# A second, separate order for the first and last four samples in a four-layer kernel, and the load of x in seven pieces

**Profiler page.** How to read it: one execution, slowest core, us unless ns; L and a number is a source line. 1 busy time by engine, 2 the same in 40 slices (tenths; PEclk the granted TensorE clock), 3 DMA queues, 4 the chain that set the end, 5 groups by cost and what they waited for, 6 DMA issues and landing times.

```text
span 523.4 us, 11417 instructions
## 1 busy us (share of the span) xinstructions
PE 460.6 (88%) x3750; PEld 375.2 (72%) x3750; DVE 447.7 (86%) x1374; ACT 408.3 (78%) x1482; POOL 353.1 (67%) x447
## 2 busy tenths in 40 slices
PE   2355788888888889999999999999999998989897
PEld 1333566666666667788888888888888876779796
DVE  3998899999999999999999999999999995453213
ACT  2123788888888889999999999999999988866452
POOL 2656688888888888888888888888888852130000
PEclk9956899999999999999999999999999999999999
DMA  7220000000001110011111111111110012124642
GB/s 201 70 71 6 7 6 7 6 6 7 7 5 47 48 46 6 2 46 47 47 46 52 48 45 48 46 46 48 47 48 16 22 41 83 40 67 135 203 130 72
DMA packets 37340, 25.78 MB, mean 49 GB/s; under 512 B 3585, under 2 KB 32929, under 8 KB 37153
## 3 DMA queue, kind: packets, MB, share of 16 engines
q1 hardware_dynamic: 36416, 23.19, 15.5%
q10 hardware_dynamic: 864, 1.87, 1.1%
HBM read 22.95 MB, written 2.10 MB: 48 GB/s over the span
## 4 chain that ended last, share of the span: by engine, by line
PE 47%; DVE 43%; ACT 4%; DMA 2%; issue 2%; POOL 1%; SPq 0%; DVEq 0%; POOLq 0%
PE psum L751 5%; PE psum L1004 4%; PE psum L1024 4%; PE psum L787 4%; DVE p L1122 3%; DVE idxf L1191 3%; DVE psum L1213 3%; DVE psum L1230 3%; DVE o L1272 3%; DVE o L1248 3%; DVE p L1170 3%; DVE nmx L1325 2%; PE psum L1011 2%; DVE sum L1194 2%; PE psum L992 2%
## 5 line engine op out<-in xcount | busy, mean ns | idle before, releaser
L493 POOL TENSOR_TENSOR prod_qk<-qkv 128x1024 f32<-128x1024 f32 x32 | 66.3, 2072 | 4.0 <-ACT qkv L633 4.0
L483 POOL TENSOR_TENSOR prod_qk<-qkv 128x1024 f32<-128x1024 f32 x29 | 60.3, 2080 | 0.9 <-ACT qkv L633 0.9
L678 ACT ACTIVATE p<-psum,nmx 128x128 f32<-128x128 f32 x128 | 45.4, 382 | 0.0
L672 ACT ACTIVATE p<-psum,nmx 128x128 f32<-128x128 f32 x128 | 44.3, 356 | 1.3 <-DVE nmx L1325 1.2
L1325 DVE TENSOR_REDUCE nmx<-psum 128x8 f32<-128x1024 f32 x32 | 38.8, 1214 | 6.2 <-PE psum L755 6.1
L470 POOL TENSOR_TENSOR rn<-ssm,minus_half 128x1 f32<-128x1 f32 x32 | 17.6, 551 | 36.4 <-DVE ssm L1259 36.4
L856 PE MATMUL psum<-pack_b,ctx_ring 128*128 128x512 f32 x64 | 36.6, 654 | 5.6 <-ACT p L672 5.4
L411 POOL TENSOR_TENSOR rstd<-var,minus_half 128x4 f32<-128x4 f32 x38 | 38.8, 1021 | 3.0
L751 PEld LDWEIGHTS psum<-kT,qT 64*128 64x128 f32 x512 | 31.1, 187 | 13.2 <-ACT qT L610 13.2
L1213 DVE TENSOR_REDUCE psum<-prod_qk 128x128 f32<-128x1024 f32 x32 | 38.9, 1214 | 0.0
L751 PE MATMUL psum<-kT,qT 64*128 64x128 f32 x512 | 37.2, 285 | 1.9 <-ACT qT L610 1.9
(11 more groups left out here) (245 smaller groups left out, 1637.2 us busy)
## 6 DMA issues: line engine op xcount, KB each, us to landing
w1s<-in_W SPq DMA_DIRECT2D x32, 256.0 KB, 2.8
w2s<-in_W SPq DMA_DIRECT2D x32, 256.0 KB, 3.2
ctx_ring<-in_ctxT SPq DMA_DIRECT2D x32, 64.0 KB, 1.8
out<-o_out SPq DMA_DIRECT2D x16, 128.0 KB, 1.8
x_all<-in_x SPq DMA_DIRECT2D x4, 448.0 KB, 5.4
pack_b<-in_pack_b ACTq DMA_DIRECT2D x1, 1025.0 KB, 5.5
pack_a<-in_pack_a ACTq DMA_DIRECT2D x1, 279.5 KB, 3.2
bufT<-in_biases ACTq DMA_DIRECT2D x1, 192.0 KB, 4.3
```

The source lines that it names most:

```text
L483: nc.gpsimd.tensor_tensor(pqk, qv, kv, ALU.mult)
L493: nc.gpsimd.tensor_tensor(pqk, qv, kv, ALU.mult).then_inc(S["qka"], 1)
L678: last = nc.scalar.activation(p1[:, 1, c, :], PB["s1_1"][:, c * P:(c + 1) * P], ACT.Exp, bias=nmx1[:, k % 2, 4 + c:5 + c], accum_out=sm1[: ...
```

**Old kernel.**

- median of 3 runs: 525.55 us (524.19 to 527.04)
- profiled execution: 525.24 us, span 523.4 us
- instructions: 11417
- PE busy: 460.6 us (88%)
- DVE busy: 447.7 us (86%)
- ACT busy: 408.3 us (78%)
- POOL busy: 353.1 us (67%)
- chain that ended last: PE 47%, DVE 43%, ACT 4%, DMA 2%, issue 2%

**Reference program.**

```python
x = x + tanh(g_xattn[0]) * L0_xattn(ctx, ctx, layernorm(x))  # q,k,v = 128->128; per token 16x16 scores over heads
x = x + tanh(g_ffn[0])   * L0_ffn(layernorm(x))              # x @ W.T + gated low-rank path (top 1 of ranks 1,2,4,8)
x = x + tanh(g_xattn[1]) * L1_xattn(layernorm(x), ctx, mask) # layernorm, 8 heads of 64, softmax over 128 context rows
x = x + tanh(g_ffn[1])   * L1_moe(layernorm(x))              # top 2 of 8 experts, 128->512->128, 20 slots per sample and expert
# L1_moe
probs = softmax(x @ Wr + br); topk_p, topk_e = top_k(probs, 2)
pos = rank of a token within its expert; keep = pos < cap     # cap = 20
h = relu(buf @ W1[e] + b1[e]); y = h @ W2[e] + b2[e]
out = sum over the 2 experts of y[slot] * p * keep
```

**Modification.** Most sample pieces now stand up to three times in their engine's `step`: once with `EARLY` lags for samples 0 to 3, once with `LAG` for the middle ones, once with `LATE` lags for the last four. `LAG`, `BANK` (the PSUM bank of each product) and the order of the pieces within `step` are new on every engine. No piece changes its engine, its tile or its operation. Waits are written out as needed by the new order; `var` and `nmean` get two buffers. x comes in seven pieces, and sample 1 is loaded by itself as the third DMA. Setup pieces keep their work and move in the order. Which pieces have a semaphore changes by a few.

```diff
-X_CHUNKS = ((0, 1), (1, 4), (4, 11), (11, 18), (18, 25), (25, 32))
+X_CHUNKS = ((0, 1), (1, 2), (2, 4), (4, 11), (11, 18), (18, 25), (25, 32))
 LAG = {
...
-    "su_sim": 2, "su_proj": 1, "su_scale": 1, "su_fold": 2, "su_bias2": 2, "su_late": 4, "su_wo1": 5, "ctx_in": 10,
-    "st_a": 0, "st_f": 4, "st_q": 5, "st_r": 7, "aggr": 1, "ln": 3, "xn_a": 1, "xn_f": 4, "xn_q": 5, "xn_r": 7,
...
-    "e3w": 62, "e3h0": 44, "e3h0c": 45, "e3h1": 44, "e3h1c": 45, "e3h2": 43, "e3h2c": 44, "e3h3": 43, "e3h3c": 44,
-    "e3y": 44, "e3yc": 51, "rc0": 24, "c0t": 29, "c0ys": 29, "c0m": 30, "c0f": 31, "c0o": 41, "rc1": 30, "c1t": 37,
...
+    "su_sim": 12, "su_proj": 12, "su_scale": 12, "su_fold": 13, "su_bias2": 13, "su_late": 15, "su_wo1": 11,
+    "ctx_in": 1, "st_a": 10, "st_f": 14, "st_q": 15, "st_r": 17, "aggr": 11, "ln": 17, "xn_a": 9, "xn_f": 12,
...
+    "e2h1": 44, "e2h1c": 43, "e2h2": 44, "e2h2c": 43, "e2h3": 45, "e2h3c": 44, "e2y": 45, "e2yc": 47, "e3w": 65,
+    "e3h0": 65, "e3h0c": 59, "e3h1": 65, "e3h1c": 59, "e3h2": 65, "e3h2c": 59, "e3h3": 65, "e3h3c": 59, "e3y": 66,
...
 }
+HEAD, TAIL = 4, 4
+EARLY = {
+    "st_a": 9, "st_f": 14, "st_q": 15, "st_r": 17, "aggr": 11, "ln": 17, "xn_a": 9, "xn_f": 12, "xn_q": 13,
...
+}
+
+LATE = {
+    "st_a": 10, "st_f": 14, "st_q": 15, "st_r": 17, "aggr": 11, "ln": 17, "xn_a": 9, "xn_f": 12, "xn_r": 15,
...
+}
+def live(t, piece, lag=LAG):
+    lo, hi = FIRST.get(piece, 0), COUNT.get(piece, B)
+    if lag is EARLY:
+        hi = HEAD
+    elif lag is LATE:
+        lo = hi - TAIL
+    else:
+        lo = HEAD if piece in EARLY else lo
+        hi = hi - TAIL if piece in LATE else hi
+    return lo <= t - lag[piece] < hi
...
-        var = sb("var", [P, 4])
-        nmean = sb("nmean", [P, 4])
+        var = sb("var", [P, 2, 4])
+        nmean = sb("nmean", [P, 2, 4])
...
             load_x(0)
             load_ctx(0)
+            load_x(1)
             sp.dma_start(gates[:, 0:2], a["g_xattn"].partition_broadcast(P)).then_inc(d_gate, 16)
             sp.dma_start(gates[:, 2:4], a["g_ffn"].partition_broadcast(P)).then_inc(d_gate, 16)
-            load_x(1)
-            load_ctx(1)
...
+            load_ctx(1)
+            load_x(2)
```

The order within `step` is rewritten in the same way on each of the engines; one example, on GpSimd:

```diff
-                if live(t, "o0n"):
-                    k = t - LAG["o0n"]
-                    done(pool, "o0a", k)
+                if live(t, "o0n", EARLY):
+                    k = t - EARLY["o0n"]
+                    pool.wait_ge(S["rs0"], signalled("rs0", k))
+                    pool.wait_ge(S["o0b"], signalled("o0b", k))
                     nc.gpsimd.tensor_tensor(o0n[:, k % 2, :].rearrange("p (h d) -> p h d", h=H0),
...
```

More of the change, by code:

```diff
@@ new lines, in step @@
+                if live(t, "dwTc", EARLY):
+                    k = t - EARLY["dwTc"]
+                    act.wait_ge(S["dwT"], signalled("dwT", k))
+                    nc.scalar.copy(dwT[0:NR, k % 2, :], PB["dwT"][0:NR, 0:P]).then_inc(S["dwTc"], 1)
+                if live(t, "dwTc"):
+                    k = t - LAG["dwTc"]
+                    act.wait_ge(S["dwT"], signalled("dwT", k))
+                    nc.scalar.copy(dwT[0:NR, k % 2, :], PB["dwT"][0:NR, 0:P]).then_inc(S["dwTc"], 1)
+                if live(t, "p0", LATE):
+                    k = t - LATE["p0"]
+                    act.wait_ge(S["nmx"], signalled("nmx", k))
+                    for c in range(4):
+                        last = nc.scalar.activation(p1[:, 0, c, :], PB["s1_0"][:, c * P:(c + 1) * P], ACT.Exp,
+                                                    bias=nmx1[:, k % 2, 0 + c:1 + c], accum_out=sm1[:, 0 + c:1 + c])
+                    last.then_inc(S["p0"], 1)
@@ new lines, in step @@
+                if live(t, "bufc"):
+                    k = t - LAG["bufc"]
+                    act.wait_ge(S["disp_mm"], signalled("disp_mm", k))
+                    nc.scalar.copy(bufT[:, :, (k % HELD) * CAP:(k % HELD + 1) * CAP], PB["disp_mm"][:, 0:ES].rearrange("p (e s) -> p e s", e=E)).then_inc(S["bufc"], 1)
+                if live(t, "p1"):
+                    k = t - LAG["p1"]
+                    for c in range(4):
+                        last = nc.scalar.activation(p1[:, 1, c, :], PB["s1_1"][:, c * P:(c + 1) * P], ACT.Exp,
+                                                    bias=nmx1[:, k % 2, 4 + c:5 + c], accum_out=sm1[:, 4 + c:5 + c])
+                    last.then_inc(S["p1"], 1)
@@ new lines, in step @@
+                if live(t, "p1", EARLY):
+                    k = t - EARLY["p1"]
+                    for c in range(4):
+                        last = nc.scalar.activation(p1[:, 1, c, :], PB["s1_1"][:, c * P:(c + 1) * P], ACT.Exp,
+                                                    bias=nmx1[:, k % 2, 4 + c:5 + c], accum_out=sm1[:, 4 + c:5 + c])
+                    last.then_inc(S["p1"], 1)
+                if live(t, "vc"):
+                    k = t - LAG["vc"]
+                    act.wait_ge(S["v"], signalled("v", k))
+                    nc.scalar.copy(v1[:, k % 3, :], PB["v"][:, :]).then_inc(S["vc"], 1)
@@ new lines, in step @@
+                if live(t, "e1h3"):
+                    k = t - LAG["e1h3"]
+                    pe.wait_ge(S["bufc"], signalled("bufc", k + 15))
+                    pe.wait_ge(S["e0yc"], signalled("e0yc", k + 7))
+                    mm(PB["e1h3"][:, 0:HB], w1s[:, (E * 1 + k) % 3, 3 * P:4 * P], bufT[:, k, HB * 1:HB * 2], start=True, stop=True).then_inc(S["e0h3"], 1)
+                if live(t, "pT1"):
+                    k = t - LAG["pT1"]
+                    pe.wait_ge(S["pn1"], signalled("pn1", k))
+                    if k >= 11:
+                        pe.wait_ge(S["e0h3c"], signalled("e0h3c", k - 11))
+                    if k >= 20:
+                        pe.wait_ge(S["e0yc"], signalled("e1yc", k - 20))
+                    if k >= 29:
+                        pe.wait_ge(S["e0h2c"], signalled("e2h2c", k - 29))
+                    for c in range(4):
+                        last = nc.tensor.transpose(PB["pT1"][:, c * P:(c + 1) * P], p1[:, 1, c, :], ident[:, :])
+                    last.then_inc(S["pT1"], 1)
@@ new lines, in step @@
+                if live(t, "pT1", EARLY):
+                    k = t - EARLY["pT1"]
+                    pe.wait_ge(S["pn1"], signalled("pn1", k))
+                    if k >= 11:
+                        pe.wait_ge(S["e0h3c"], signalled("e0h3c", k - 11))
+                    if k >= 20:
+                        pe.wait_ge(S["e0yc"], signalled("e1yc", k - 20))
+                    if k >= 29:
+                        pe.wait_ge(S["e0h2c"], signalled("e2h2c", k - 29))
+                    for c in range(4):
+                        last = nc.tensor.transpose(PB["pT1"][:, c * P:(c + 1) * P], p1[:, 1, c, :], ident[:, :])
+                    last.then_inc(S["pT1"], 1)
@@ new lines, in step @@
+                if live(t, "pv", EARLY):
+                    k = t - EARLY["pv"]
+                    pe.wait_ge(S["pT1c"], signalled("pT1c", k))
+                    for c in range(4):
+                        for n in range(2):
+                            r = slice(n * D1, (n + 1) * D1)
+                            h = 2 * c + n
+                            last = mm(PB["pv"][r, c * P:(c + 1) * P], v1[:, k % V_HELD, h * D1:(h + 1) * D1], pT[:, n, c, :], start=True, stop=True,
+                                      skip_group_check=True)
+                    last.then_inc(S["pv"], 1)
@@ new lines, in step @@
+                if live(t, "combT"):
+                    k = t - LAG["combT"]
+                    pe.wait_ge(S["comb"], signalled("comb", k))
+                    pe.wait_ge(S["pT0c"], signalled("pT0c", k + 4))
+                    if k >= 1:
+                        pe.wait_ge(S["combTc"], signalled("combTc", k - 1))
+                    cm = flat(comb[:, k % 2, :, :])
+                    for c in range(2):
+                        last = nc.tensor.transpose(PB["combT"][0:HALF, c * P:(c + 1) * P], cm[:, c * HALF:(c + 1) * HALF], ident[:, :])
+                    last.then_inc(S["combT"], 1)
@@ new lines, in step @@
+                if live(t, "combT", LATE):
+                    k = t - LATE["combT"]
+                    pe.wait_ge(S["comb"], signalled("comb", k))
+                    pe.wait_ge(S["pT0c"], signalled("pT0c", k + 4))
+                    if k >= 1:
+                        pe.wait_ge(S["combTc"], signalled("combTc", k - 1))
+                    cm = flat(comb[:, k % 2, :, :])
+                    for c in range(2):
+                        last = nc.tensor.transpose(PB["combT"][0:HALF, c * P:(c + 1) * P], cm[:, c * HALF:(c + 1) * HALF], ident[:, :])
+                    last.then_inc(S["combT"], 1)
@@ new lines, in step @@
+                if live(t, "c2t"):
+                    k = t - LAG["c2t"]
+                    pe.wait_ge(S["c0f"], signalled("c1f", k + 3))
+                    if k >= 2:
+                        pe.wait_ge(S["c0ys"], signalled("c2ys", k - 2))
+                    for c in range(4):
```

(195 more changed lines are left out.)

2168 lines of the change are left out of this document (1427 added, 741 removed), and 38 rows, old and new, of tables (BANK, EARLY, LAG, SIGNALS).

**Forecast.** The prediction took TensorE and VectorE as full in the middle, with gains only at the two ends where samples fill and drain. Sum: 525.5 - 3 - 2 - 2 = 518.5 us, range 508 to 530 us.

**Effect.** The kernel now needs 1.5% less time.

| | before | after |
|---|---|---|
| median (6 runs each) | 525.58 us (524.19 to 527.22) | 516.23 us (515.96 to 523.55) |
| profiled execution | 525.24 us, span 523.4 us | 516.21 us, span 514.2 us |
| PE, DVE busy | 460.6, 447.7 us | 457.0, 432.0 us |
| ACT, POOL busy | 408.3, 353.1 us | 404.8, 355.0 us |

The ratio after to before is 0.9846, with a 95% interval of 0.9807 to 0.9885: the kernel became faster by 1.5% (the two medians lie 1.8% apart). Four of the six runs after lie within 0.3 us, the other two at 520.04 and 523.55 us.

A forecast was written before the change was run, and what follows sets the result against it.

The forecast's parts named there:

- The middle is full, so nothing can be gained there: From 300 to 400 us TensorE and VectorE are full; beyond one or two per cent of waiting, no gain: counted unchanged.
- The load of x, 3 us: At the start, sample 1 loaded alone ahead of the gates cuts VectorE's 7.1 us wait for x; gain 3 us.
- The mask's conversion, 2 us: Near 42 us, a separate order for the first four samples fills VectorE's gaps around the 1.97 us conversion; gain 2 us.
- The weights' load at the end, 2 us: At 491 us, another mix of pieces hides part of the 4.71 us load of expert weights; gain 2 us.
- The other side: A new 0.4 us wait in each sample costs 13 us, less 7 us gained: about 531 us; slower, chance 0.19.

**Why the prediction was right in its total and wrong in its reasons.**

**What was measured and why.** The kernel went from 525.58 to 516.23 us; the prediction had said 518.5 us. The main cause is that the new order takes one tiny VectorE operation, the cast of 128 x 2 expert indices, out of the way of GpSimd's products. Before, it took 744 ns in the mean, and in 27 of 32 samples it ended 23 to 27 ns behind the GpSimd product that was running; after, it takes 187 ns in the mean, and VectorE is busy for 432.0 instead of 447.7 us. Three runs show the cause. With nothing changed in the kernel before but the indices' tile, put into PSUM, the cast took 152 ns and the kernel 513.93 us. The same edit in the kernel after changed nothing that can be told apart (515.82 us). And the kernel after with this cast moved 2.5 us later, beside GpSimd's products, took 534.91 us, slower than the kernel before. Taken over the whole kernel, the rest of the new order gives no gain that can be seen: with the cast free of waits in both, the old order took 513.93 us and the new one 515.82 us. It is not neutral in each stretch, though. The page "SBUF — State Buffer" of the Trainium skill, section "SBUF: two separate sides", states the lock that fits this; that it is this lock and nothing else between the two engines is inferred from the ends of the operations and from the edit to PSUM.

**The middle is full, so nothing can be gained there.** This was the step that failed. The prediction counted the middle of the kernel before as unchanged, because VectorE was busy for 97.97 us of the 100 us from 300 to 400 us, and it read that as work. But about 0.7 us of every 13 were a wait that the profile counts as busy, inside one cast. With the start of this cast as the mark of a sample, the lead of the kernel after grew from 1.64 us at the first sample to 10.03 us at the last: 8.4 us came from the stretch that was counted as unchanged. The prediction had also allowed it one or two per cent of waiting at most, and 8.4 us are 2.2% of the 387 us between the first and the last mark. VectorE and TensorE both set limits: for samples 5 to 9 the distance from one to the next fell by 0.54 us, from 13.02 to 12.48 us, while from sample 10 to 23, with TensorE busy for 167.46 of 168.07 us in the kernel after, the lead grew by only 0.14 us a sample ((7.43 - 5.67) / 13). From sample 23 to 27 it grew by 3.95 us, where the old order with the cast freed gained only 0.57 us; this part is of the new order and not of the cast alone, and its cause is open.

**The load of x, 3 us.** The prediction counted 3 us for loading sample 1 by itself and earlier. This was over-sized. Sample 1's statistics did start at 6.01 instead of 7.66 us, but VectorE's total wait for x stayed 7.1 us and its last wait for x ended at 7.76 instead of 7.66 us: the 5.04 us load of samples 1 to 3 on the chain became a 2.34 us load of samples 2 and 3, issued 2.8 us later (5.39 against 2.59 us). With x loaded as before in the new order, VectorE's statistics near 45 us came 0.8 to 1.5 us later than in five traces with the new load. The time was then 518.67 us, which is not clear of the kernel after.

**The mask's conversion, 2 us.** The prediction took the 1.97 us that the mask's conversion has on the chain as work, behind which a better order could fill VectorE's gaps. The gaps did get smaller (12.48 against 11.00 us busy from 39 to 52 us). But most of the 1.97 us was not work either: the long conversion took 1974 ns before and 722 ns after, and ended both times 0.07 to 0.08 us behind a GpSimd product, while the one beside it took 254 and 219 ns. The saving of 1.3 us is a shorter wait of the same kind as the cast's, by the timelines alone. As a gain of the kernel it is not seen by itself: load and mask together gave at most the 1.64 us at the first sample's mark, where 5 us had been counted, and with one and the same head that mark scatters from 85.33 to 89.61 us.

**The weights' load at the end, 2 us.** The prediction counted 2 us for hiding a part of the last expert group's load of weights. They did not come. The load is on the chain as before, 4.08 us instead of 4.71, and the lead shrank from 10.03 us at the last sample's mark to 9.2 us at the end. The separate order of the last four samples is another matter: with it undone, the trace lost about 1.8 us from sample 25 to the end.

**The other side.** The prediction named a new wait repeated in each sample as the way to lose 13 us. The new order brought no such wait. That one repeated wait can cost so much is shown by the kernel after with the cast moved beside GpSimd's products: its casts became 18.6 us longer in sum, and it lost 18.7 us.

That the sum of 518.5 us lies so near to 516.23 us is thus luck, out of two errors that nearly cancel: 7 us counted at the ends, where 1.64 us at the start less 0.8 us at the end came, and none in the middle, where 8.4 us came.

**What to carry to other kernels.**

Where VectorE is near 100% busy, look for groups whose minimum and median durations differ widely for one shape: a 256-element cast with 160/869/1081 ns has a wait inside, and the waits' view does not list it. Lay VectorE's and GpSimd's timelines side by side and see whether the slow instruction ends with the other engine's. Here a tile in PSUM freed the cast in both orders (12.0 us for one line in the old one), while a place in the order did so only where the two engines kept in step: in the kernel after, two of the first four casts still waited.

**What the runs showed of the hardware that was not expected.**

- A VectorE cast from SBUF to SBUF that started 53 ns or more into a GpSimd product ended 22 to 28 ns behind that product's end: 27 casts of the kernel before, 2 of the kernel after, and 24 of the kernel after with the cast moved beside the products. With its source in PSUM it took 151 to 160 ns in all 32 samples of the kernel before, 27 of them beside a product.
- Within about 35 ns of a product's recorded start both outcomes were seen. In the kernel after, two casts that started 31 ns behind the recorded start of a product took 152 ns, and the products 1148 and 1147 ns; with the cast of the middle samples moved, a cast that started 36 ns behind one took 1101 ns and the product 1113 ns.
- Under GpSimd's power on 128 x 4 elements, recorded with 1.02 us, the same cast took 168 to 170 ns. The page "SBUF — State Buffer" of the Trainium skill, section "SBUF: two separate sides", has the lock held for the whole instruction; for this instruction, as far as its recorded length goes, the measurement says otherwise.
- Not every VectorE operation beside a product grew: the normalisation of the probabilities, with one source in PSUM, took 675 to 689 ns before, in 64 executions of which 57 overlapped a product, and 661 to 689 ns after.
- In the traced execution of the kernel before with the indices in PSUM the granted clock was 1.00 (2.4 GHz) from 26 to 39 us, where it was 0.50 (1.2 GHz) in the kernel before; TensorE was busy for 7.22 and 7.28 us of this stretch, and in both it had been idle from 24 to 26 us. Yet the mark of sample 0 was not earlier (88.84 against 87.32 us): no gain from the higher clock in the head is seen in these two traces.
